# A four-layer network on one core: the 16-wide causal attentions in two exact parts of q and k, two heads in the row halves of TensorE

## The chip, the cores and the metric

The kernel runs on one core of a Trainium2 chip. The metric is the device time of one execution in microseconds (us), the median of several runs. It computes a network of four layers as one program: stages follow one another, each with its own blocks of code for TensorE (PE, with its weight loads shown as PEld), VectorE (DVE), ScalarE (ACT), GpSimd (POOL) and SyncE (SP, whose part here is to issue transfers).

## What is computed

Each layer is `x = x + attention(norm(x)) * silu(ffn(norm(x)))` on 4 x 1024 tokens of width 256, in float32. The change concerns the attentions of the second and third layer. Both have 16 heads of width 16 and are causal; the second layer rotates q and k first:

```python
q, k, v = (to_heads(q), to_heads(k), to_heads(v))      # (B, 16, 1024, 16)
q, k = _apply_rope(q, cos, sin), _apply_rope(k, cos, sin)
scores = jnp.einsum('bhqd,bhkd->bhqk', q, k) * scale
scores = jnp.where(causal, scores, jnp.finfo(scores.dtype).min)
attn = jax.nn.softmax(scores, axis=-1)
out = jnp.einsum('bhqk,bhkd->bhqd', attn, v)
```

The weights are drawn large (q's and k's are scaled by 8), so scores are large, and their rounding and the row maxima matter: the kernel multiplies q and k as sums of rounded parts.

## The kernel before

**Stages.** The two narrow attentions are the stages "a1" and "a2", both `narrow_attention_stage`; each stands behind a projection, "p1" (with rotation) and "p2", both `project_stage` with `parts=True`. In a trace, names begin with the stage's letter alone (`p_`, `a_`). On the time axis of the profiled execution p1 has 701 to 849 us, a1 853 to 1456, p2 1897 to 1974, a2 1979 to 2583.

**The projection** goes through eight half batches of 512 tokens. For each of J = 4 tiles (two of q, two of k) PE sums twelve matmuls (L416), ACT copies the result (L475), in p1 PE rotates and DVE combines (L518). Then the tile is split into three bf16 parts: ACT casts the high part (L458), DVE subtracts (L521), ACT casts the middle part (L462), DVE subtracts again (L524). SP stores all three to DRAM (`q_parts`, `k_parts`). The copies of V (L484) stand behind all casts on ACT.

**A unit** of the narrow attention is four heads (HG) of one batch: 16 units, NU = 4 in a round of the loop (`Fori(0, 3)`, then the last round written out). For each unit SP loads q and k so that the six pairs of parts, of 16 rows each, stand stacked on 96 partitions (`PART_PAIRS`): one bf16 matmul then sums all six products. Three further rows carry the negative row maximum in three parts against ones in `ks`: 99 rows. PE works a unit twice:

- *Scores* (`piece`, L1054, mask L1056): queries on partitions, keys in columns, 38 pieces of up to 512 columns a unit into two banks SC. DVE takes the maximum of each piece (L1197); then the unit's maxima are split, transposed by PE, copied, stored to `m_rows` and loaded back as the rows 96 to 98 of `qs`.
- *Transposed scores* (`step`, L1080, mask L1083) with the maxima subtracted, keys on partitions, into two tiles ST of 1024 columns (two banks each); ACT takes the exponentials (L1170, 22 a unit) into `pT`; PE multiplies by V and a column of ones (`values`, L1095) in the four column quarters, a head in each, into OT, of 1024 columns: key block by key block, each over all queries from the diagonal on. ACT copies OT (L1178), PE transposes it back (L1069), DVE divides (L1220).

**Order.** It is written out by hand. While PE does the steps of unit n, it weaves in the pieces of unit n + 1 from number LEAD = 14 on and the first 14 of n + 2, by the list `PIECES_AT` for each key block:

```python
for kb in range(QB):
    shared.append([])
    for _ in range(PIECES_AT[kb]):
        shared[kb].append(("piece", 1, LEAD + k) if k < NP - LEAD else ("piece", 2, k - (NP - LEAD)))
        k += 1
        if k == NP - LEAD + 4:
            shared[kb].append(("maxima", 1, 0))
```

A piece waits until DVE has used its bank (`sc_used`), a step until ACT has emptied its tile (`e_ready`), values until all exponentials of their key block are done (`e_ready`). The first unit's pieces stand ahead of the loop, with nothing beside them.

## Time and profile before

| | before |
|---|---|
| median of 3 runs | 4505.31 us (4503.14 to 4505.93) |
| span of the profiled execution | 4508.3 us |
| PE busy in it | 3632.4 us, 81% |
| DVE busy | 2219.4 us, 49% |
| ACT busy | 1696.1 us, 38% |
| POOL busy | 547.6 us, 12% |

The table is the page's head. The profiled execution's span stands 3 us above the median of the runs. Busy times are over the whole program of some twenty stages, so a share says little of one stage; windows and timelines of the two narrow attentions do. Granted clock 1.00 is 2.4 GHz, 0.50 is 1.2 GHz. A record of a matmul lasts from its first column in to its last result out, so successive records overlap; what a matmul costs PE is seen from the starts.

### The profile page before, as it was taken

How to read it: one execution, taken by the hardware profiler on the slowest of the kernel's cores; microseconds unless marked ns; L12 is line 12 of the kernel's file. 1: busy time of each engine (PE TensorE's matmuls, PEld its weight loads, DVE VectorE, ACT ScalarE, POOL GpSimd, SP SyncE). 2: the span in 40 equal slices, each digit the busy share in tenths (PEclk: the TensorE clock that was granted, in tenths of full speed). 3: DMA queues.
4: the chain of work that ended last, by engine and by line, in shares of the span. 5: the costliest groups of instructions: out<-in, count | busy, mean ns of one | idle time of the engine just before them, and what ended most of it. 6: DMA issues, size and time to landing. Idle time of an engine off the chain costs nothing. (4 is left out here: it accounts for less than half of the span.)

```text
span 4508.3 us, 67855 instructions
## 1 busy us (share of the span) xinstructions
PE 3632.4 (81%) x22248; PEld 2558.4 (57%) x22248; DVE 2219.4 (49%) x4112; ACT 1696.1 (38%) x2820; POOL 547.6 (12%) x382
## 2 busy tenths in 40 slices
PE   5798956699998545679999839936997999998978
PEld 4687844344443444544444326624666888887867
DVE  3233246677775640557777500035775666664201
ACT  3333324255555221345555502212323444443321
POOL 0011212300000000010000020021441111111210
PEclk9899977799999776779999959967998999999999
DMA  5321154734551133793455152255333222221145
GB/s 192 106 73 51 42 192 170 136 46 61 66 67 30 53 61 124 242 204 45 63 65 67 27 185 81 94 195 182 135 131 104 81 62 81 81 63 57 40 131 150
DMA packets 457627, 454.87 MB, mean 101 GB/s; under 512 B 103485, under 2 KB 377600, under 8 KB 455952
## 3 DMA queue, kind: packets, MB, share of 16 engines
q1 hardware_dynamic: 454352, 444.39, 37.4%
q0 software_dynamic: 3072, 7.83, 0.5%
q8 instruction: 121, 1.98, 0.2%
q14 instruction: 82, 0.67, 0.1%
HBM read 265.20 MB, written 187.48 MB: 100 GB/s over the span
## 5 line engine op out<-in xcount | busy, mean ns | idle before, releaser
L1197 DVE TENSOR_REDUCE a_pm<-a_SC 128x1 f32<-128x512 f32 (+3 forms) x1216 | 768.2, 660 | 260.2 <-PE a_SC L1056 148.2
L1170 ACT ACTIVATE a_pT<-a_ST 128x1024 f32<-128x1024 f32 (+3 forms) x704 | 583.5, 868 | 483.0 <-PE a_ST L1080 284.6
L1054 PE MATMUL a_SC<-a_ks,a_qs 96*128 96x512 bf16 (+3 forms) x1536 | 489.4, 349 | 87.2 <-DMA a_maskT<-in_maskT 51.3
L1080 PE MATMUL a_ST<-a_qs,a_ks 99*128 99x512 bf16 (+3 forms) x1536 | 420.4, 334 | 12.2 <-ACT a_pT L1170 7.6
L416 PE MATMUL p_Q<-p_x,p_w 128*128 128x512 f32 x1152 | 344.1, 444 | 88.9 <-DVE p_w L528 73.1
L693 PE MATMUL a_O<-a_v,a_pT 128*128 128x128 f32 (+1 forms) x2816 | 414.9, 294 | 0.0
L736 ACT ACTIVATE a_prob<-a_SC,a_nmax 128x1024 f32<-128x1024 f32 (+7 forms) x288 | 225.9, 784 | 495.3 <-DVE a_nmax L778 464.2
L1054 PEld LDWEIGHTS a_SC<-a_ks,a_qs 96*128 96x128 bf16 x1536 | 150.4, 100 | 415.4 <-DVE a_pm L1197 262.5
L693 PEld LDWEIGHTS a_O<-a_v,a_pT 128*128 128x128 f32 x2816 | 372.9, 192 | 11.6
L667 PE MATMUL a_SC<-a_kp,a_qp 128*128 128x512 f32 (+2 forms) x1344 | 348.2, 391 | 28.7 <-DVE a_kp L811 22.3
L416 PEld LDWEIGHTS p_Q<-p_x,p_w 128*128 128x128 f32 x1152 | 223.7, 197 | 187.7 <-issue 140.6
L1095 PE MATMUL a_OT<-a_pT,a_vp 128*32 128x512 f32 (+3 forms) x3072 | 327.3, 498 | 0.0
L778 DVE TENSOR_REDUCE a_nmax<-a_SC 128x1 f32<-128x1024 f32 (+7 forms) x288 | 232.3, 807 | 152.8 <-PE a_SC L670 79.7
L667 PEld LDWEIGHTS a_SC<-a_kp,a_qp 128*128 128x128 f32 x1344 | 234.2, 192 | 65.0 <-issue 32.6
L1080 PEld LDWEIGHTS a_ST<-a_qs,a_ks 99*128 99x128 bf16 x1536 | 150.8, 99 | 167.6 <-ACT a_pT L1170 49.6
L683 PE MATMUL a_T<-a_ident,a_prob 128*128 128x128 f32 x1408 | 205.0, 276 | 40.8 <-ACT a_prob L736 40.0
L545 POOL TENSOR_TENSOR p_tc<-p_qs,p_cos 128x512 f32<-128x512 f32 x128 | 170.8, 1340 | 475.0 <-ACT p_qs L475 474.4
L218 PE MATMUL n_S<-n_wo,n_oT 128*128 128x256 f32 x768 | 195.2, 418 | 25.3 <-ACT n_oT L243 25.3
L1083 PE MATMUL a_ST<-a_maskT,a_identb 128*128 128x128 bf16 x1024 | 212.2, 221 | 0.0
L1056 PE MATMUL a_SC<-a_mask,a_identb 128*128 128x128 bf16 x1024 | 211.1, 231 | 0.0
L1409 DVE TENSOR_TENSOR f_h<-f_U,f_sg 128x512 f32<-128x512 f32 x96 | 66.3, 691 | 270.1 <-ACT f_sg L1376 270.1
L218 PEld LDWEIGHTS n_S<-n_wo,n_oT 128*128 128x128 f32 x768 | 160.0, 211 | 57.2 <-ACT n_oT L243 25.7
(217 smaller groups left out, 5396.1 us busy)
## 6 DMA issues: line engine op xcount, KB each, us to landing
a_qs<-q_parts SPq DMA_DIRECT2D x192, 128.0 KB, 6.7
a_ks<-k_parts SPq DMA_DIRECT2D x192, 128.0 KB, 7.2
q<-p_fin SPq DMA_DIRECT2D x80, 256.0 KB, 2.0
xnT<-n_xnT SPq DMA_DIRECT2D x32, 512.0 KB, 2.9
p_xT<-xnT SPq DMA_DIRECT2D x32, 512.0 KB, 4.8
n_g<-g SPq DMA_DIRECT2D x32, 512.0 KB, 6.8
r_w<-in_re_w SPq DMA_DIRECT2D x16, 1024.0 KB, 8.6
a_q<-q SPq DMA_DIRECT2D x32, 512.0 KB, 4.1
```

The source lines that it names most:

```text
L218: last = pe.matmul(SP_[t // 2][:, t % 2, :], oT[:, t * o_chunks + c, :], wo[:, c, :], start=(c == 0), stop=(c == o_chunks - 1))
L416: last = pe.matmul(QP[j % 2][:], wt[a][:, c, j * P:(j + 1) * P], xs[b][:, u, c, :], start=term == terms[0], stop=term == terms[-1])
L667: last = pe.matmul(SC[k][:, lo:hi], q[:, u, h, c, qb * P:(qb + 1) * P], key[:, u, c, lo:hi], start=term == terms[0], stop=term == terms[-1 ...
L693: last = pe.matmul(O[k][:], pT[:, k, b, :], vt[:, u, b, :], start=(b == 0), stop=(b == nb[s] - 1))
L736: act.activation(prob[:, k, 0:nb[s] * P], SC[k][:, 0:nb[s] * P], ACT.Exp, bias=nmax[:, k:k + 1], accum_out=rsum[:, s % 4:s % 4 + 1]).then_ ...
L778: dve.tensor_reduce(nmax[:, k:k + 1], SC[k][:, 0:nb[s] * P], AX, ALU.max, negate=True).then_inc(m_ready, 1)
L1054: last = pe.matmul(bank, qs[0:KR, u, j, qb * P:(qb + 1) * P], ks[0:KR, u, j, lo:hi], start=True, stop=not diag)
L1080: last = pe.matmul(src[:, j - j0, lo:hi], ks[0:KR + NR, u, j, kb * P:(kb + 1) * P], qs[0:KR + NR, u, j, kb * P + lo:kb * P + hi], start=Tr ...
L1083: last = pe.matmul(src[:, j - j0, 0:P], identb[:], maskT[:], start=False, stop=True)
L1095: last = pe.matmul(OT[32 * j:32 * j + 32, lo:hi], vp[:, u % 2, kb, j, :], pT[:, kb % 2, j, lo - kb * P:hi - kb * P], start=(kb == 0), stop ...
L1170: act.activation(dst, src, ACT.Exp).then_inc(e_ready, 1)
L1197: dve.tensor_reduce(pm[:, j:j + nh, qb, lo // 512:lo // 512 + 1], src, AX, ALU.max).then_inc(sc_used, 1)
```

## The change

**Projection.** With `parts=True` a tile is split into two parts of the 4-byte type F32R (fp32r in what follows): ACT casts the high part, DVE subtracts once. The middle cast and the second subtraction are gone; the parts are 4 bytes wide in place of 2.

```diff
-            part = st.sb("part", [P, FS, 3, CH], BF16)
-            rest = st.sb("rest", [P, FS, CH])
+            part = st.sb("part", [P, FS, 2, CH], F32R)
...
-                    def mid(j):
-                        act.wait_ge(r1_ready, n * J + j + 1)
-                        act.copy(part[:, j, 1, :], rest[:, j]).then_inc(mid_ready, 1)
...
-                            dve.tensor_tensor(rest[:, j - 1], fin[:, j - 1], part[:, j - 1, 0, :], ALU.subtract).then_inc(r1_ready, 1)
-                        if parts and j >= 2:
-                            dve.wait_ge(mid_ready, m - 2 + 1)
-                            dve.tensor_tensor(part[:, j - 2, 2, :], rest[:, j - 2], part[:, j - 2, 1, :], ALU.subtract).then_inc(tile_ready, 1)
+                            dve.tensor_tensor(part[:, j - 1, 1, :], fin[:, j - 1], part[:, j - 1, 0, :], ALU.subtract).then_inc(tile_ready, 1)
```

**Narrow attention.** Three pairs of parts, 48 rows, and the maximum in two parts: 50 rows. Rows 0 to 49 hold heads 0 and 2 of a unit (t = 0), rows 64 to 113 heads 1 and 3 (t = 1), so that two matmuls use the two row halves of the array. SC is two tiles of two banks, one bank for each half (20 pieces a unit); ST is three single banks (40 exponentials a unit); OT is one bank. Steps go by query half h: four of queries 0 to 511, eight of 512 to 1023. Masks are added through half identities (`identh`), 128 and 64 columns. `pT` has three buffers, LEAD is 10, the pieces are spread over steps by a cost of columns, and the scores of step s + 1 stand ahead of the values of step s.

```diff
-PART_PAIRS = [(0, 0), (0, 1), (0, 2), (1, 0), (1, 1), (2, 0)]
+PART_PAIRS = [(0, 0), (0, 1), (1, 0)]
+RT = 2
+HS = HG // RT
+RH = P // RT
-NR = 3
-PIECES_AT = [3, 7, 6, 6, 4, 4, 4, 4]
-LEAD = 14
+NR = 2
+LEAD = 10
+MAXIMA_AFTER = 2
+HALF = 512
...
-        SC = [st.ps(f"SC{k}") for k in range(2)]
-        ST = [st.ps(f"ST{k}", (P, S)) for k in range(2)]
-        OT = st.ps("OT", (P, S))
+        SC = [st.ps(f"SC{k}", (P, RT, HALF)) for k in range(2)]
+        ST = [st.ps(f"ST{k}") for k in range(3)]
+        OT = st.ps("OT")
...
+                for x, s in enumerate(ss):
+                    for t in range(RT):
+                        rows = slice(t * RH, t * RH + KR)
+                        last = pe.matmul(bank_of(q)[:, t, x * w:(x + 1) * w], qs[rows, u, s, qb * P:(qb + 1) * P], ks[rows, u, s, lo:hi],
+                                         start=True, stop=not on_diag)
+                    if on_diag:
+                        for half in range(2):
+                            for t in range(RT):
+                                rows = slice(t * RH, (t + 1) * RH)
+                                last = pe.matmul(bank_of(q)[:, t, (x + 1) * w - P + half * RH:(x + 1) * w], identh[rows, half, :],
+                                                 maskh[rows, half, half * RH:P], start=False, stop=half == 1)
...
+            def scores(i, u, s, pair):
+                h, kb, lo, w, uses = steps[s]
+                mine = [(u * UB + ubase[s] + k, *uses[k]) for k in range(pair * RT, (pair + 1) * RT)]
+                for m, _, _ in mine:
+                    pe.wait_ge(e_ready, i * NE_ + (former(m) + 1 + HELD))
...
+                        pairs = [("scores", k) for k in range(len(steps[nxt[2]][4]) // RT)] if nxt else []
+                        work = pairs[:1] + [("values", 0)] + pairs[1:]
```

The first round is written out ahead of the loop as well, and SP's loads wait for the memset of the ones rows of their unit:

```diff
+        def loop(eng, body):
+            body(0, True, True)
+            with eng.Fori(1, units // NU - 1) as i:
+                body(i, False, True)
+            body(units // NU - 1, False, False)
...
-            pool.memset(ks[KR:P], 1.0).then_inc(ones_set, 1)
+            for u in range(NU):
+                pool.memset(ks[RH // 2:RH, u].bitcast(F32), 1.0).then_inc(ones_low, 1)
...
+            for u in range(NU):
+                sp.wait_ge(ones_low, u + 1)
+                sp.wait_ge(ones_high, u + 1)
                 load_qk(0, u)
```

Each unit's q and k come by 24 transfers in place of 12, of the same bytes in all.

**How the order moves.** TensorE in a1, before, in a step late in a unit: pieces with their masks (L1054, L1056; a1_SC0 and 1 are the two banks), the values of one key block, then transposed scores with their masks.

```order
L1054 MATMUL a1_SC0<-a1_ks,a1_qs 128x512
L1056 MATMUL a1_SC0<-a1_mask,a1_identb 128x128
L1089 REGISTER_ALU
L1095 MATMUL a1_OT<-a1_pT,a1_vp 32x384 x4
L1050 REGISTER_ALU
L1054 MATMUL a1_SC1<-a1_ks,a1_qs 128x512
L1056 MATMUL a1_SC1<-a1_mask,a1_identb 128x128
L1050 REGISTER_ALU
L1054 MATMUL a1_SC0<-a1_ks,a1_qs 128x512
L1056 MATMUL a1_SC0<-a1_mask,a1_identb 128x128
L1080 MATMUL a1_ST1<-a1_qs,a1_ks 128x128
L1083 MATMUL a1_ST1<-a1_maskT,a1_identb 128x128
```

The same engine after, in steps of the second query half whose rows are 512 wide: L1078 is now the pieces (two matmuls, one for each row half), L1084 their masks, L1108 the transposed scores, L1130 the values.

```order
L1108 MATMUL a1_ST1<-a1_qs,a1_ks 128x512
L1108 MATMUL a1_ST2<-a1_qs,a1_ks 128x512
L1078 MATMUL a1_SC1<-a1_ks,a1_qs 128x512 x2
L1108 MATMUL a1_ST0<-a1_qs,a1_ks 128x512
L1108 MATMUL a1_ST1<-a1_qs,a1_ks 128x512
L1130 MATMUL a1_OT<-a1_pT,a1_vp 32x512 x4
L1078 MATMUL a1_SC0<-a1_ks,a1_qs 128x512 x2
L1084 MATMUL a1_SC0<-a1_maskh,a1_identh 128x128 x2
L1084 MATMUL a1_SC0<-a1_maskh,a1_identh 128x64 x2
L1108 MATMUL a1_ST2<-a1_qs,a1_ks 128x512
L1108 MATMUL a1_ST0<-a1_qs,a1_ks 128x512
L1078 MATMUL a1_SC1<-a1_ks,a1_qs 128x512 x2
```

What moved: a piece fills two banks with a pair of matmuls, the two banks of a transposed pair are refilled one pair after another, and between the values and the pair that follows them there stands one piece.

ScalarE in the first projection, before: the copies of Q (L475), high casts (L458) and middle casts (L462) ahead of V's copies (L484).

```order
L475 ACTIVATE p_qs<-p_Q 128x512
L454 REGISTER_ALU
L458 CAST p_part<-p_fin 128x512
L462 CAST p_part<-p_rest 128x512
L454 REGISTER_ALU
L458 CAST p_part<-p_fin 128x512
L462 CAST p_part<-p_rest 128x512 x2
L481 REGISTER_ALU
L483 ISA
L484 COPY p_v<-p_V 128x512
L483 REGISTER_ALU
L484 COPY p_v<-p_V 128x512
```

And after: L469 is the copy of Q, L455 the high cast, L476 the copy of V.

```order
L469 ACTIVATE p_qs<-p_Q 128x512
L451 REGISTER_ALU
L455 CAST p_part<-p_fin 128x512
L451 REGISTER_ALU
L455 CAST p_part<-p_fin 128x512
L473 REGISTER_ALU
L475 ISA
L476 COPY p_v<-p_V 128x512
L475 REGISTER_ALU
L476 COPY p_v<-p_V 128x512
```

The four middle casts are gone, and V's first copy stands right behind the last high cast.

## Rows read from the trace of the kernel before

**Rows 1.** The page's first part: busy time of each engine.
```profile
PE 3632.4 (81%) x22248; PEld 2558.4 (57%) x22248; DVE 2219.4 (49%) x4112; ACT 1696.1 (38%) x2820; POOL 547.6 (12%) x382
```

**Rows 2.** Windows: stretch: length, busy PE, PEld, DVE, ACT, POOL, clock, DMA share, GB/s.
```profile
870.00:910.00 40.00, 33.58 (x116) 10.18 (x116) 33.64 (x58) 0.00 (x0) 1.22 (x2) 0.50 1.03 123
...
974.10:1008.20 34.10, 32.91 (x268) 14.69 (x267) 26.38 (x49) 19.19 (x24) 0.61 (x1) 1.00 0.49 65
...
1053.50:1060.50 7.00, 6.95 (x32) 3.15 (x32) 3.31 (x5) 3.88 (x4) 0.00 (x0) 0.54 1.08 139
...
1901.00:1976.00 75.00, 66.86 (x373) 56.72 (x371) 48.75 (x70) 64.35 (x117) 0.00 (x0) 0.99 0.76 251
```

**Rows 3.** Timeline of PE: start, length, line, result<-sources, weights, columns, records, idle before.
```profile
940.60 0.22 PE L1056 MATMUL a_SC<-a_mask,a_identb 128*128 128x128 bf16 x1
940.75 0.85 PE L1095 MATMUL a_OT<-a_pT,a_vp 128*32 128x384 f32 x8
941.53 0.39 PE L1054 MATMUL a_SC<-a_ks,a_qs 96*128 96x512 bf16 x1
...
1102.12 0.22 PE L1056 MATMUL a_SC<-a_mask,a_identb 128*128 128x128 bf16 x1
1102.27 1.07 PE L1095 MATMUL a_OT<-a_pT,a_vp 128*32 128x512 f32 x8
1103.27 0.34 PE L1054 MATMUL a_SC<-a_ks,a_qs 96*128 96x384 bf16 x1
...
1104.05 0.38 PE L1080 MATMUL a_ST<-a_qs,a_ks 99*128 99x512 bf16 x1
1104.27 0.22 PE L1083 MATMUL a_ST<-a_maskT,a_identb 128*128 128x128 bf16 x1
1104.33 0.22 PE L1080 MATMUL a_ST<-a_qs,a_ks 99*128 99x128 bf16 x1
```

**Rows 4.** Waits, 940 to 1448: engine, line, for whom: total us, times, longest.
```profile
PEld a_SC L1054 <- DVE a_pm L1197: 99.9, 185, 0.8
```

**Rows 5.** Timeline of PE in other stages, and groups by line of weight loads.
```profile
757.01 3.01 PE L416 MATMUL p_Q<-p_x,p_w 128*128 128x512 f32 x12 [0.38 <-PE p_V L427]
...
3508.83 0.39 PE L667 MATMUL a_SC<-a_k,a_q 128*128 128x128 f32 x2
3509.05 0.22 PE L670 MATMUL a_SC<-a_mask,a_identb 128*128 128x128 bf16 x1
...
L1080 PEld LDWEIGHTS a_ST<-a_qs,a_ks 99*128 99x128 bf16 x506 | 49.7, 99 | 47.2 <-ACT a_pT L1170 10.8 <-issue 4.4
...
L416 PEld LDWEIGHTS p_Q<-p_x,p_w 128*128 128x128 f32 x179 | 32.7, 188 | 13.5 <-issue 5.2 <-ACT p_qs L475 1.6
```

**Rows 6.** Groups by shape: count, busy us, mean ns, idle before by releaser.
```profile
L778 DVE TENSOR_REDUCE a_nmax<-a_SC 128x1 f32<-128x1024 f32 x32 | 39.2, 1225 | 70.6 <-PE a_SC L667 70.6
L1197 DVE TENSOR_REDUCE a_pm<-a_SC 128x1 f32<-128x512 f32 x252 | 164.8, 687 | 45.1 <-PE a_SC L1054 27.0 <-PE a_SC L1056 12.4 <-DVE a_on L1220 2.1
...
L1170 ACT ACTIVATE a_pT<-a_ST 128x1024 f32<-128x1024 f32 x77 | 76.7, 1024 | 46.2 <-PE a_ST L1083 39.5 <-PE a_ST L1080 6.1
L1170 ACT ACTIVATE a_pT<-a_ST 128x512 f32<-128x512 f32 x11 | 6.6, 597 | 17.0 <-PE a_ST L1083 17.0
```

**Rows 7.** Timeline of PE at a loop's branch back in the first narrow attention.
```profile
1195.80 0.39 PE L1054 MATMUL a_SC<-a_ks,a_qs 96*128 96x512 bf16 x1 [3.50 <-issue]
```

**Rows 8.** First projection, ACT's timeline and DVE's group; second projection, ACT's group.
```profile
740.63 0.62 ACT L458 CAST p_part<-p_fin 128x512 bf16<-128x512 f32 x1 [1.40 <-DVE p_fin L518]
...
742.96 1.07 ACT L484 COPY p_v<-p_V 128x512 f32<-128x512 f32 x2
...
L524 DVE TENSOR_TENSOR p_part<-p_rest,p_part 128x512 bf16<-128x512 f32 x32 | 23.0, 719 | 0.7
...
L462 ACT CAST p_part<-p_rest 128x512 bf16<-128x512 f32 x32 | 19.9, 623 | 3.2 <-DVE p_rest L521 3.2
```

**Rows 9.** Timeline at the start of the first narrow attention.
```profile
853.10 13.75 POOL L1026 MEMSET a_ks<- 32x16384 bf16 x1 [10.76 <-POOLq L73]
```

More of the change, by code:

```diff
@@ new lines, in narrow_attention_stage, with step_cost, piece_cost @@
+        NS = len(steps)
+        ubase = [sum(len(x[4]) for x in steps[:s]) for s in range(NS + 1)]
+        UB = ubase[NS]
+        NE_ = NU * UB
+        diag = [kb * P >= h * HALF for h, kb, _, _, _ in steps]
+        HELD = len(ST)
+        AHEAD = 2 * NS
+        assert NS % NBUF == 0 and (NU * PU) % len(SC) == 0
+        def step_cost(s):
+            return sum(160 + len(ss) * steps[s][3] for _, ss in steps[s][4])
+        def piece_cost(p):
+            _, lo, hi, ss = pieces[p]
+            return 160 + RT * len(ss) * (hi - lo)
@@ new lines, in narrow_attention_stage @@
+        stream = [("piece", 1, LEAD + k) for k in range(NP - LEAD)]
+        stream += [("piece", 2, k) for k in range(MAXIMA_AFTER)] + [("maxima", 1, 0)]
+        stream += [("piece", 2, k) for k in range(MAXIMA_AFTER, LEAD)]
+        total = sum(piece_cost(p) for _, _, p in stream)
+        ends = [sum(step_cost((x + 1) % NS) for x in range(s + 1)) for s in range(NS)]
+        shared, seen = [[] for _ in range(NS)], 0
+        for e in stream:
+            at = next(s for s in range(NS) if ends[s] * total > seen * ends[-1])
+            shared[at].append(e)
+            if e[0] == "piece":
+                seen += piece_cost(e[2])
@@ L1040, in _, with body @@
+            def body(i, first, more):
+                for u in range(NU):
+                    if u + 1 < NU or more:
+                        values_in(*ahead_of(i, u, 1))
+            values_in(0, 0)
+            loop(pool, body)
         @block.tensor
         def _(pe):
-            pe.sem_inc(av_ready, 2)
+            pe.sem_inc(av_ready, AHEAD)
             pe.wait_ge(consts_in, 64)
             def piece(i, u, p, q):
-                qb, lo, hi, j0, nh = pieces[p]
+                qb, lo, hi, ss = pieces[p]
@@ new lines, in first_step, with body @@
+            def first_step(i, u):
+                pe.wait_ge(m_loaded[u % 2], (i * (NU // 2) + u // 2 + 1) * (16 * RT))
+            def body(i, first, more):
+                for u in range(NU):
+                    n, n_ahead = i * NU + u, followers(u, more)
+                    q = seq(i, u, first, more)
+                    for s in range(NS):
+                        if s + 1 < NS:
+                            nxt = (i, u, s + 1)
+                        else:
+                            nxt = (*ahead_of(i, u, 1), 0) if n_ahead else None
+                        pairs = [("scores", k) for k in range(len(steps[nxt[2]][4]) // RT)] if nxt else []
+                        work = pairs[:1] + [("values", 0)] + pairs[1:]
+                        mine = events(s, n_ahead, before(u, first))
+                        if nxt and nxt[2] == 0:
+                            first_step(nxt[0], nxt[1])
+                        for k, (kind, x) in enumerate(work):
+                            if kind == "values":
+                                values(i, u, s)
+                            else:
+                                scores(*nxt, x)
+                            for what, a, p in mine[len(mine) * k // len(work):len(mine) * (k + 1) // len(work)]:
+                                if what == "piece":
+                                    piece(*ahead_of(i, u, a), p, q)
+                                elif what == "maxima":
+                                    maxima_transpose(n + 1, q)
+                                else:
+                                    out_transpose(n + a, p, q)
+                                q = q + 1
@@ L1144, in _ @@
             for p in range(LEAD):
-                if p == LEAD // 2:
+                if p == MAXIMA_AFTER:
                     maxima_transpose(0, NP + p)
-                piece(0, 1, p, NP + p + (p >= LEAD // 2))
-            pe.wait_ge(ones_set, 3)
-            early_steps(0, 0)
-            def body(i, more):
-                for u in range(NU):
-                    unit(i, u, more)
-            with pe.Fori(0, units // NU - 1) as i:
-                body(i, True)
-            body(units // NU - 1, False)
+                piece(0, 1, p, NP + p + (p >= MAXIMA_AFTER))
@@ L1187, in _, with body @@
+            def body(i, first, more):
+                for u in range(NU):
+                    for s in range(NS):
+                        if s + 1 < NS:
+                            exps(i, u, s + 1)
+                        elif followers(u, more):
+                            exps(*ahead_of(i, u, 1), 0)
+                        if s in (3, NS - 1):
+                            copy(i * NU + u, 0 if s == 3 else 1)
+            exps(0, 0, 0)
+            loop(act, body)
         @block.vector
```

420 lines of the change are left out of this document (195 added, 225 removed).

## The prediction

> **What bounds the kernel now.** I first read the page's head for the size of things (PE is busy 81% of the span [rows 1]) and then the windows of the two narrow attentions, which the change rewrites. A steady unit (four heads of one batch) takes 34.1 us, and in it PE is busy 32.9 us, DVE 26.4, ACT 19.2, at a granted clock of 1.00 [rows 2]. So PE ends last in a unit, but a busy PE in these records includes time after a matmul's last column, so I go by starts in the timeline. There a 512-column bf16 matmul is followed by the next after 0.22 us and a 128-column mask after 0.06; the eight value matmuls of 512 columns (four instructions, side by side in the column quarters, with two records each) hold PE for 1.09 us (from 0.06 after the start of the mask ahead to the next start), those of 384 columns for 0.87, and by the same slope those of 256 and 128 for 0.65 and 0.43 [rows 3]. The work of a unit: scores and transposed scores are 2 x (18432 + 4096 of masks) = 45056 columns x 0.43 ns = 19.4 us; values 6 x 1.09 + 2 x (0.87 + 0.65 + 0.43) = 10.4; nine transposes of 128 columns and 4 bytes at 0.11 [rows 5], 1.0. That is 30.8, so PE waits about 3.3 us a unit, mostly for the maxima that free a bank (99.9 us in 185 waits over 15 units, counted at the weight loads, so in part covered) [rows 4].
>
> **The change, part by part.** Units first (32 of them), then what surrounds them.
>
> *Scores in two row halves.* The columns stay, but two heads run in one pass, so 48 pairs a unit (24 of 512 columns, 8 each of 384, 256, 128) take the place of 96 matmuls, if the halves overlap. No row shows row halves at work; the column quarters do overlap (eight of 512 columns within a record of 1.07 us, where one alone has 0.39) [rows 3]. fp32r matmuls follow each other after (3.01 - 0.39)/11 = 0.24 us at 512 columns, of which I take 0.23, as one change of weights in the group shows a gap, and two of 128 columns hold PE for 0.22 (3508.83 to 3509.05), 0.11 each; between lie 256 and 384, 0.12 and 0.17 [rows 5]. Pairs: 24 x 0.23 + 8 x 0.17 + 8 x 0.12 + 8 x 0.11 = 8.7 us. Bounds: 8.7, and 17.4 if the halves don't overlap. I take 8.7, since the quarters are the nearest row.
>
> *Masks.* 32 groups of two pairs (128 and 64 columns). Columns alone are 0.08 us; the next fp32r load may be exposed behind them, since two 128-column fp32r matmuls stand 0.11 apart where bf16 ones stand 0.06. I take 0.14, 4.5 us in all (bounds 0.10 and 0.20: 3.2 and 6.4).
>
> *Values and transposes.* The same twelve groups, 10.4 us. The nine full transposes now stand among half-array matmuls, so each of the three visits changes the array's division twice: 6 x 0.09 (the gap ahead of the values: 0.15 from the mask's start in place of 0.06 [rows 3]) + 1.0 = 1.5. Fifteen times a group of fp32r begins behind such a change with an exposed load of about 0.09: 1.4. That is the difference between the bf16 weight loads' 99 ns in the record and the 188 of the 4-byte ones [rows 5]. A rule speaks against the change here: the Trainium skill (TensorE: Matmul & The Clock Gate, section "Weight-path perf modes") says that the fast weight load is on when there are 128 weights and the type is not FP32. The 99 and 188 ns agree, and the change gives the faster one up; were each of the 96 score loads exposed by their difference of 0.09, the unit would be 8.6 us dearer, by the rule and these rows. PE's own work: 8.7 + 4.5 + 10.4 + 1.5 + 1.4 = 26.5 us, 4.3 less than now.
>
> *DVE* gets 20 maxima over two banks in place of 38. A 1024-column maximum takes 1.225 us, a 512-column one 0.69 [rows 6]; 768 lies between, 0.96. The 20 are 2 of 512, 14 of 1024 and 4 of 768 columns: 1.4 + 17.1 + 3.8 = 22.4, less 20 x 0.05 of overlap, plus about 3 for the unit's maxima, copy and normalising: 24.4. ACT gets 40 exponentials in place of 22: 18432 x 0.83 ns (from 0.597 and 1.024 us) + 40 x 0.08 (what is left of the fixed part when they overlap, an estimate) + 1.0 for two copies of 512 columns [rows 6] = 19.5. Neither exceeds 26.5.
>
> *A new wait.* With three banks a pair of transposed scores may start only when the first exponential of the pair before is done, and the values of a step only after both. From the end of a 512-column pair: 0.16 until its result is there (0.39 - 0.23), 0.60 for the exponential, 0.05 for each of two signals = 0.86 us, in which PE has one score piece (0.23 to 0.4): about 0.5 idle; the next pair takes 0.24, and the values wait until 0.86 + 0.50: another 0.26. That is 0.75 in each of the five or six steps whose rows are 512 wide, about 4 us, some of which falls on waits for DVE that exist anyway. Queued behind this wait on PE are the next piece, so DVE, and the next unit's maxima. Waits per unit: 3.3 if it costs nothing, 7.3 if all is added; I take 6.0, as ACT's slack in such a step (2.5 us against 4 x 0.5) is small. A unit then takes 26.5 + 6.0 = 32.5 us (bounds 29.8 and 33.8): 1.6 less. 28 x 1.6 + 4 x 1.5 (the last two of a stage have few pieces) = **51 us less**.
>
> *Loop.* Each stage now branches back twice, and each time PE stands some 3.5 us for issue [rows 7], with the clock low in the 7 us behind it (0.54 [rows 2]) although PE's work then is hardly stretched; against a unit's 34.1 the branch costs 5 us in all, an estimate of mine between 3.5 and 3.5 + half of 7. With the first round written out one branch is left: 2 x 5 = **10 less** (bounds 0 and 12).
>
> *Projections.* In the first, ACT is done with the last cast of the high part at 741.25 and goes to the copies of V only at 742.96, having waited for the middle part: 1.7 us sooner without it, and DVE has four subtractions of 0.72 less, 2.9 us [rows 8]. I take 2.6, between the two and nearer DVE's, x 8 = **21 less** (bounds 14 and 30). In the second, ACT is busy 64 of 75 us and loses 19.9, PE with 67 becomes the bound, and the DMA share of 0.76 grows with 4/3 of the part bytes [rows 2, 8]: **4 less** (bounds 0 and 7).
>
> *Start of a stage.* SP's first loads now wait for a memset of a 32 x 2048 part (13.75 us for 16384 columns in the trace, so 1.7 for 2048 [rows 9]); nothing covers that: 2 x 2 = **4 more**. The loads keep their bytes and are 24 a unit in place of 12, while PE's and DVE's work on the first unit shrinks (bounds -8 and +8).
>
> Sum: -51 - 10 - 21 - 4 + 4 = -82. The profiled execution's span is 4508.3 us, 3 above the median of the runs; from the median of 4505.3 that gives **4423 us**.
>
> **The rivals.**
>
> *The clock falls (slower than before).* While the first unit's maxima are made, PE waits for DVE between pieces; it streams 31232 columns in 40 us, 26 us of columns at 1.2 GHz, and the granted clock stays at 0.50 throughout; after 3.5 us of nothing it fell as well [rows 2]. A steady unit now streams 27 us of columns in 34.1 and keeps 1.00. The new one has 19 (7.7 + 2.6 + 7.7 + 1.0) in 32.5, unevenly: in the narrow diagonal steps much of PE's time is loads and waits. If the clock falls there, the columns take twice as long: 26.5 + 19 = 45.5 of work and less waiting, about 49 us, 16.5 more. The gain of 82 is gone once 82/(32 x 16.5) = 16% of the units' time runs at the lower level; with a third it is 4423 + 176 = 4599. For it speaks that waits are spread over every step; against it that 1.00 holds now in stretches where PE waits for DVE. Chance 0.28.
>
> *The halves overlap only in part (the change doesn't do all it says).* If the two halves' weight loads go one after the other, no pair takes less than 0.22 us (8 x 0.05 + 8 x 0.105 + 8 x 0.11 = 2.1 more) and each mask group 0.17 more (5.4): 7.5 x 32 = 240, 4663; with no overlap at all 4770. Against it: eight quarter matmuls, each with a load of its own, fit into one 1.07 us group [rows 3]. The Trainium skill (TensorE: Matmul & The Clock Gate, "Measured speedup vs the span model") gives 3.07x for four row tiles; taken as the same loss for two, pairs and masks would be 3.9 us dearer, 4548 by an estimate from that page. Chance 0.13.
>
> *The wait for the exponentials is covered.* If it falls wholly on waits for DVE that are there anyway, a unit takes 29.8 us: 4423 - 32 x 2.7 = 4337. DVE's 24.4 us allow it; that all three engines must then mesh without loss speaks against. Chance 0.10.
>
> **How the numbers follow.** Forecast 0.49, rivals 0.28, 0.13 and 0.10. Of the forecast's own bounds (4340 to 4490) nearly all is faster by more than 0.2% (9 us, about what a measurement of this kernel can tell from none): 0.46; with 0.10 of the last rival and 0.04 of mild cases of the first, faster 0.60. Within 0.2%: 0.05. Slower: 0.35. The range goes from 4340 up to 4640, which leaves out the heavier part of the first two rivals and the fastest tail.
>
> **What would show it.** In the profile after: pairs of L1078 and L1108 that start within some 10 ns; 26 to 27 us of PE work and a unit of 32 to 33 us; the longest wait of PE for ACT's exponentials, not for maxima; DVE's 1024-column maxima at 1.23 us; the granted clock at 1.00 in 940 to 1400. Wrong would be: a granted clock of 0.5 inside units, pairs that start 0.2 us apart, a first projection whose half batches are no shorter.

## The result and the profile after

The changed kernel takes **4559.9 us** (median of 4 runs, 4544.7 to 4584.1) against 4504.2 of the kernel before: ratio 1.0133, 95% interval 1.0103 to 1.0164. It is slower by 56 us where 82 less were forecast. The time lies inside the range given, and on the other side of no change. The runs of the kernel before differ by 5 us, those of the changed one by 39, and they go with the mean granted clock: 4544.7 us at 0.884, 4558.7 at 0.880, 4561.1 at 0.882, 4584.1 at 0.873.

The first part of the page after, which answers to [rows 1], and the granted clock in 40 equal slices of the span, in tenths; behind it the same line of the page before:

```profile
span 4542.9 us, 70825 instructions
...
PE 3562.1 (78%) x24296; PEld 2573.0 (57%) x24296; DVE 2117.6 (47%) x3418; ACT 1706.3 (38%) x3328; POOL 534.8 (12%) x388
...
PEclk9899978699988776878999859967999999999999
```

```profile
PEclk9899977799999776779999959967998999999999
```

PE, DVE and ACT together have no more to do than before. In five of the twelve slices of the two attentions (8 to 13 and 18 to 23) the clock's digit is one lower: in 8, 12, 13, 19 and 23. To see where, each attention is cut at ACT's second copy of OT in each unit. Times in us, with the granted clock where it isn't 1.00:

| | a1 before | a1 after | a2 before | a2 after |
|---|---|---|---|---|
| first maximum to first transposed scores | 39.6 (0.50) | 39.8 (0.50) | 39.8 (0.50) | 42.5 (0.50) |
| steps of the first unit | 36.0 (0.92) | 49.5 (0.64) | 36.0 (0.92) | 46.6 (0.70) |
| the next 13 units | 453.5 | 464.6 | 453.7 | 459.1 |
| the last two | 52.9 | 66.9 | 52.6 | 70.9 |
| behind them | 1.6 | 2.1 | 1.6 | 2.1 |
| sum | 583.5 | 623.0 | 583.7 | 621.2 |

Against this stands the first projection, 163.7 us before and 136.0 after; the second has 99.7 and 99.2. In the profiled executions that is 39.5 + 37.5 - 27.7 - 0.5 = 48.8 more; the span grew by 34.6, as untouched stages were 14 us quicker this time (from profile to profile they take 3060 to 3076 us in all).

Windows of the changed kernel (columns as in [rows 2]): the stretch ahead of the steps, the first unit, a unit at full clock, the unit with the branch (the jump back to the start of the loop), one in which the clock fell, the last.

```profile
844.50:884.30 39.80, 26.59 (x169) 14.21 (x167) 32.26 (x34) 0.00 (x0) 1.22 (x2) 0.50 0.96 122
884.30:933.80 49.50, 43.22 (x339) 19.60 (x339) 22.85 (x26) 23.71 (x46) 0.61 (x1) 0.64 0.11 21
1108.20:1141.60 33.40, 29.29 (x333) 14.21 (x333) 23.65 (x29) 20.73 (x43) 0.62 (x1) 1.00 0.48 66
1176.60:1220.90 44.30, 32.85 (x333) 15.56 (x334) 23.74 (x29) 20.83 (x43) 0.61 (x1) 0.88 0.35 52
1254.40:1295.30 40.90, 37.83 (x333) 17.43 (x333) 23.92 (x29) 20.77 (x44) 0.62 (x1) 0.75 0.40 56
1429.60:1465.40 35.80, 30.02 (x204) 11.00 (x202) 1.36 (x4) 18.71 (x39) 0.00 (x0) 0.63 0.03 8
```

The same places of the kernel before: the first unit, the unit with a branch, the last.

```profile
910.60:946.60 36.00, 35.06 (x263) 15.54 (x264) 25.47 (x46) 18.98 (x24) 0.00 (x0) 0.92 0.01 2
...
1048.80:1088.70 39.90, 35.62 (x266) 16.04 (x265) 26.43 (x49) 20.90 (x26) 0.62 (x1) 0.91 0.43 56
1428.80:1452.90 24.10, 22.45 (x184) 8.42 (x184) 1.30 (x5) 18.89 (x24) 0.00 (x0) 1.00 0.05 12
```

All units of the first attention as one stretch, before and after:

```profile
910.60:1452.90 542.30, 517.09 (x4120) 228.70 (x4120) 387.71 (x708) 309.90 (x385) 8.62 (x14) 0.99 0.38 52
```

```profile
884.40:1467.00 582.60, 500.94 (x5085) 238.78 (x5085) 346.97 (x412) 334.08 (x673) 8.61 (x14) 0.90 0.34 49
```

Two things are to be seen. A unit at full clock takes 33.4 us in the loop and 34.0 to 34.2 in the rounds written out, not 32.5: the rewriting takes nearly 4 us of busy time from PE and 0 to 0.7 from the unit. And wherever the clock is at 0.50 for a part of a unit, the unit is 1 to 7 us longer, the first and the last 11 to 16. Over all units the granted clock went from 0.99 to 0.90 (a2: from 0.99 to 0.91), though PE has less to do.

TensorE's timeline in such a full-clock unit answers to [rows 3] and [rows 5]:

```profile
1017.33 0.50 PE L1078 MATMUL a_SC<-a_ks,a_qs 48*128 48x512 f32 x2
1017.67 0.40 PE L1108 MATMUL a_ST<-a_qs,a_ks 50*128 50x512 f32 x2
1017.90 0.39 PE L1078 MATMUL a_SC<-a_ks,a_qs 48*128 48x512 f32 x2
1018.84 0.50 PE L1108 MATMUL a_ST<-a_qs,a_ks 50*128 50x512 f32 x2 [0.54 <-ACT a_pT L1188]
1019.27 1.07 PE L1130 MATMUL a_OT<-a_pT,a_vp 128*32 128x512 f32 x8
1020.27 0.50 PE L1078 MATMUL a_SC<-a_ks,a_qs 48*128 48x512 f32 x2
1020.60 0.27 PE L1084 MATMUL a_SC<-a_maskh,a_identh 64*128 64x128 bf16 x4
1020.70 0.49 PE L1108 MATMUL a_ST<-a_qs,a_ks 50*128 50x512 f32 x2
1021.01 0.41 PE L1078 MATMUL a_SC<-a_ks,a_qs 48*128 48x512 f32 x2
1021.25 0.28 PE L1084 MATMUL a_SC<-a_maskh,a_identh 64*128 64x128 bf16 x4
1021.95 0.50 PE L1108 MATMUL a_ST<-a_qs,a_ks 50*128 50x512 f32 x2 [0.42 <-ACT a_pT L1188]
```

A row with x2 is a pair of row halves. Its two matmuls overlap wholly: the pair at 1017.67 is followed by the next after 0.23 us, the price of one. But a pair that comes behind anything else (values, masks, a wait) has a record of 0.50 in place of 0.39, and where the next one has nothing to wait for, that starts 0.31 to 0.34 later. Masks cost 0.10 themselves (1020.60 to 1020.70), and the pair behind them 0.08 more (0.31).

### The profile page after: what moved, and what is told of

The parts are those of the page before. It is cut to its first block and busy times, and to the rows that moved or that the text cites. A ratio compares the mean times of both kernels' runs of the same rounds, so it can differ in the third digit from the quotient of the medians.

```text
span 4542.9 us, 70825 instructions
## 1 busy us (share of the span) xinstructions
PE 3562.1 (78%) x24296; PEld 2573.0 (57%) x24296; DVE 2117.6 (47%) x3418; ACT 1706.3 (38%) x3328; POOL 534.8 (12%) x388
## 5 line engine op out<-in xcount | busy, mean ns | idle before, releaser
L1226 DVE TENSOR_REDUCE a_pm<-a_SC 128x2 f32<-128x1024 f32 (+3 forms) x640 | 695.1, 1116 | 395.2 <-PE a_SC L1078 237.7
L1188 ACT ACTIVATE a_pT<-a_ST 128x512 f32<-128x512 f32 (+2 forms) x1280 | 642.0, 555 | 486.5 <-PE a_ST L1116 303.9
L1108 PE MATMUL a_ST<-a_qs,a_ks 50*128 50x512 f32 (+3 forms) x1536 | 334.9, 438 | 124.6 <-ACT a_pT L1188 94.7
L1078 PE MATMUL a_SC<-a_ks,a_qs 48*128 48x512 f32 (+3 forms) x1536 | 352.6, 464 | 89.9 <-DMA a_maskTh<-in_maskTh 51.9
L1130 PE MATMUL a_OT<-a_pT,a_vp 128*32 128x512 f32 (+3 forms) x3072 | 365.6, 551 | 26.4 <-ACT a_osb L1193 20.7
L1078 PEld LDWEIGHTS a_SC<-a_ks,a_qs 48*128 48x128 f32 x1536 | 160.1, 205 | 357.7 <-DVE a_pm L1226 170.1
L1108 PEld LDWEIGHTS a_ST<-a_qs,a_ks 50*128 50x128 f32 x1536 | 162.8, 202 | 216.3 <-ACT a_pT L1188 179.6
L672 PE MATMUL a_T<-a_ident,a_prob 128*128 128x128 f32 x1408 | 204.9, 276 | 35.3 <-ACT a_prob L725 34.4
L1361 PE MATMUL f_G<-f_x,f_wg 128*128 128x512 f32 x576 | 150.1, 397 | 42.7 <-DVEq L1454 39.6
L510 DVE TENSOR_TENSOR p_fin<-p_tc,p_ts 128x512 f32<-128x512 f32 x128 | 172.9, 1350 | 19.0 <-DVE p_ts L506 14.8
```

The lines of the kernel that those rows point to most:

```text
L672: last = pe.transpose(T[m % 2][:, b % 4 * P:(b % 4 + 1) * P], prob[:, k, b * P:(b + 1) * P], ident[:])
L1078: last = pe.matmul(bank_of(q)[:, t, x * w:(x + 1) * w], qs[rows, u, s, qb * P:(qb + 1) * P], ks[rows, u, s, lo:hi], start=True, stop=not o ...
L1108: last = pe.matmul(ST[m % len(ST)][:, x * w:(x + 1) * w], ks[rows, u, ss[x], kb * P:(kb + 1) * P], qs[rows, u, ss[x], lo:lo + w], start=Tr ...
L1130: last = pe.matmul(OT[32 * j:32 * j + 32, lo - h * HALF:HALF], vp[:, u % 2, kb, j, :], pT[:, s % NBUF, j // RT, j % RT, 0:w], start=(kb == ...
L1188: act.activation(dst, src, ACT.Exp).then_inc(e_ready, 1)
L1226: dve.tensor_reduce(dst, src, AX, ALU.max).then_inc(sc_used, 1)
```

## The experiments

**Does the clock make the loss?** first3: the pairs ahead of the loop three times.

```diff
+                    for r in range(rep):
+                        for t in range(RT):
...
-                piece(0, 0, p, p)
+                piece(0, 0, p, p, 3)
```

> The changed kernel, with every pair of score matmuls that stands ahead of the loop (30 pieces, while PE waits for DVE's maxima) issued three times into the same bank, the last one counting. Theory C (the clock): the loss sits where the granted clock is 0.50, above all in the first unit (94 to 97 us from the first maximum to the end of the first unit against 77 before). Denser work ahead of the steps brings the clock to 1.00 before them: that stretch falls to 75 to 82 us and the time by 30 to 40 us, to about 4525, though work is only added. Theory W (waits between engines): the added matmuls are work like any other; the stretch stays at 94 to 97 or grows by up to 10, the time is 4560 to 4580.

4579.8 us (ratio 1.018, 1.0154 to 1.0206): not faster than the changed kernel, and the time that theory W gave. Its windows of the stretch ahead of the steps and of the first unit:

```profile
845.90:892.70 46.80, 45.76 (x307) 32.25 (x309) 32.50 (x33) 0.00 (x0) 1.22 (x2) 0.50 0.82 101
892.70:932.40 39.70, 32.42 (x341) 15.74 (x337) 23.82 (x27) 23.73 (x46) 0.62 (x1) 0.89 0.14 26
```

The first unit fell from 49.5 to 39.7 us (a2: 46.6 to 39.9), at a clock of 0.89 in place of 0.64. The stretch ahead paid 7 us for it, since three matmuls at the lower level no longer fit beside a maximum. Both together take 86.5 us in place of 89.3, where theory C asked for at least 12 less.

That the added pairs brought the clock up is not shown by this, for the first unit's clock differs from execution to execution with nothing added ahead of it. It has 41.3 and 39.6 us in unroll (a1 and a2), 42.1 and 42.2 in midact, 47.9 and 51.5 in middve; these runs come below and leave that stretch as it is. Unroll's a1, then middve's a2:

```profile
890.00:931.30 41.30, 34.14 (x339) 16.59 (x339) 22.66 (x26) 23.69 (x46) 0.62 (x1) 0.85 0.13 25
```

```profile
2064.50:2116.00 51.50, 45.47 (x339) 21.17 (x339) 23.08 (x26) 23.86 (x47) 0.61 (x1) 0.60 0.11 20
```

What they do show is that the first unit's length goes with its clock: the same work takes 39.6 to 42.2 us at 0.82 to 0.90, 46.6 to 51.5 at 0.60 to 0.70. So its excess is the clock's for the most part.

dup2: every pair of transposed scores inside the loop twice.

> The changed kernel, with every pair of transposed-score matmuls inside the loop issued twice into the same banks, the second one counting: 4.3 us of PE work a unit added (24 x 0.18 us), and it stands between the wait for the exponentials and their result. Theory C: the clock stays at 1.00 through nearly all of the stage, the dips inside (11 us a stage), the cold last units (11 to 15) and part of the cold first one (10) go, and each unit grows by 2 to 4 us: in all 4540 to 4620, and not one unit below 0.97 of granted clock behind the first. Theory W: every unit grows by 4 us and nothing comes back: 4690.

4621.0 us (1.0254, 1.0237 to 1.0271). Units at full clock take 36.8 to 37.6, 3.5 more. In a2 every unit behind the first but the branch's and one (0.96) kept 1.00, and the last fell from 40.1 to 30.2; a1 still had falls (44.8 us at 0.77), and the first unit stayed at 52.1 in both. The price is theory C's upper end (4620); that no unit would be below 0.97 did not hold.

ends: the pairs ahead of the loop twice, and those of the transposed scores from the last two units on.

```diff
+                piece(0, 0, p, p, 2)
...
+                                scores(*nxt, x, 2 if not more and u >= NU - 2 else 1)
```

> The changed kernel with the score pairs ahead of the loop issued twice (three times warmed the clock, but took 7 us more there), and the pairs of transposed scores of the last two units issued twice. Theory C: the stretch up to the first step stays at 40 to 43 us, the first unit falls from 46.6 to 49.5 to about 40 us if the clock is up by then, the last from 36 to 40 to under 31: 25 to 35 us less than the changed kernel. If the first and the last unit are slow for another reason (transfers, the exchange with ACT alone), they stay within 3 us and the time is that of the changed kernel.

4536.9 us (1.0091, 1.0058 to 1.0124), 23 less than the changed kernel in the medians. The two intervals overlap (the changed kernel's begins at 1.0103), and of the 32 us by which the attentions of the profiled execution are shorter, 12 lie in the 13 middle units, which the edit does not touch. So the 23 us are not shown to come from the added work. The first units took 39.9 and 41.4 us, no less than unroll's.

The last unit is another matter. It took 35.8 us at 0.62 to 0.64 in both attentions of unroll, midact and first3, and 34.4 to 40.1 in the changed kernel and middve, with nothing added there. With its pairs doubled it took 32.9 (clock 0.90) and 30.2 (1.00) here, 33.9 and 30.2 in dup2, 30.2 twice in unends. In a2 of this run:

```profile
2562.60:2592.80 30.20, 24.32 (x248) 10.99 (x246) 1.36 (x4) 18.89 (x40) 0.00 (x0) 1.00 0.04 10
```

In the unit before it the doubling costs 4.0 us at full clock (35.1 in place of 31.1). By that price the last unit without doubling would take some 26 us at full clock, an estimate, where the kernel before has 24.2. Most of a1's loss of 11.6 us there is then the clock's, and about 2 are left; that these are the slower exchange between PE and ACT, with no pieces to hide it, was not tested alone.

**Where does it fall?** In the changed kernel nine falls inside the stages (away from the first unit, what follows the branch, and the last unit) stand 1.1 to 1.8, 14.0 to 14.3 or 24.2 to 24.3 us behind the unit's maxima transpose, and nowhere else. The midact and middve runs have the same attentions, and their falls away from those units stand at these places too (within 0.2 us), except one at 26.4; of the four in unroll's a2 one is far from them (19.3). One of the changed kernel's nine, by windows and PE's timeline:

```profile
1309.10:1312.50 3.40, 3.06 (x32) 1.44 (x28) 2.71 (x4) 2.49 (x5) 0.00 (x0) 1.00 0.00 0
1312.50:1315.90 3.40, 2.49 (x37) 1.40 (x29) 3.05 (x8) 1.04 (x3) 0.00 (x0) 1.00 0.15 39
1315.90:1319.30 3.40, 3.40 (x20) 1.10 (x20) 1.06 (x2) 1.17 (x3) 0.00 (x0) 0.50 0.06 14
```

```profile
1314.09 0.36 PE L1078 MATMUL a_SC<-a_ks,a_qs 48*128 48x256 f32 x2
1314.29 0.26 PE L1084 MATMUL a_SC<-a_maskh,a_identh 64*128 64x128 bf16 x4
1314.39 0.48 PE L1108 MATMUL a_ST<-a_qs,a_ks 50*128 50x512 f32 x2
1314.80 0.33 PE L1091 MATMUL a_SC<-a_ident,a_nb 128*128 128x128 f32 x1
1315.88 0.68 PE L1078 MATMUL a_SC<-a_ks,a_qs 48*128 48x384 f32 x2 [0.75 <-DVE a_pm L1226]
```

Narrow pieces of the unit after the next, the maxima transpose, a wait for DVE; then the clock is down. The two other places are the turn from one unit to the next and from one query half to the other: narrow steps, short values, waits for the exponentials. In the kernel before each head's columns go through PE one after another, at such places too, and the clock stayed. That the thinness of these places is what brings the clock down is read from where the falls stand; the next two runs tried it and did not bear it out here.

pad: a zero matmul ahead of most waits for ACT.

```diff
+            def pad(cols):
+                pe.matmul(OT[:, 0:cols], zz[0:RH, 0:P], zz[0:RH, P:P + cols], start=False, stop=False)
```

> The changed kernel with one more matmul (bf16, 512 columns, weights of zero, 64 rows, summed into OT, so that nothing changes there) ahead of the wait of most pairs of transposed scores: 15 or so a unit, 0.21 us each, 3.2 us of PE work a unit, placed where PE would wait for ACT (0.4 to 0.8 us a time). Theory C (what is lost is the granted clock, and it falls because PE streams too little between its waits): the dips inside the stages (11 to 15 us each) and part of the cold first and last units go, and a unit at full clock grows by no more than 1.5 us (33.5 to 35): 4500 to 4560, and hardly a unit below 0.97. Theory P (the dips come at set times, by the loop or by transfers, whatever PE streams): the dips stay, each unit grows by 1 to 3 us: 4590 to 4650.

4653.9 us (1.0356, 1.0300 to 1.0413). At full clock a unit takes 35.1 to 36.3. Falls became more frequent, and nearly all of them 15 to 16 us behind the maxima transpose: the turn of the unit, where OT is closed and no pad can stand. Theory C's fewer falls did not come; the time is just above theory P's 4590 to 4650, which asked for as many falls as before and not for more. That they came because the turn stayed as thin as it was is an explanation, not shown.

fill: PE work added at the three places only, by the lines below and two zero matmuls of 512 columns ahead of each maxima transpose.

```diff
+                for z, (m, t, ss) in enumerate(mine):
                     pe.wait_ge(e_ready, i * NE_ + (former(m) + 1 + HELD))
+                    for _ in range(2 if z == 0 and s in (0, 1, 2, 4, 5) else 0):
+                        pe.matmul(ST[m % len(ST)][:, 0:w], ks[0:KR + NR, u, ss[0], kb * P:(kb + 1) * P],
+                                  qs[0:KR + NR, u, ss[0], lo:lo + w], start=True, stop=True)
```

> The changed kernel with added PE work only where the clock was seen to fall: for steps 0, 1, 2, 4 and 5 of a unit the first matmul of a pair is issued twice more, between the wait for its own bank and the wait for its partner's (so while PE waits for ACT anyway), and two zero matmuls of 512 columns stand ahead of each maxima transpose (where PE waits for DVE). About 3 us of PE work a unit. Theory T (the clock falls behind a few thin stretches of the unit: 1 to 2, 14 and 24 us after the maxima transpose): the falls at these places go, the dips inside a stage sink from 11 to 15 us to under 5, units at full clock stay within 0.5 of 33.4 to 34.1: 4525 to 4545. Theory R (the falls come at random or by something outside PE): as many dips as before, 4555 to 4600.

4594.2 us (1.0186, 1.0161 to 1.0211). In a2 every steady unit but the branch's kept 1.00; in a1 three fell slightly (0.91 to 0.95). But a unit takes 35.7 to 36.0, 2 us more and not 0.5, and the unit with the branch 54. The time is in theory R's range (4555 to 4600). a2 is as theory T says, but in each of a1's three units the clock fell 14.9 us behind the maxima transpose (in one also at 1.2), at the turn of the unit, though work had been added there. So the places are known, and what decides whether the clock falls at them stays open.

**The loop.** unroll: the rounds written out.

```diff
-            with eng.Fori(1, units // NU - 1) as i:
+            for i in range(1, units // NU - 1):
                 body(i, False, True)
```

> The changed kernel with the rounds of both narrow attentions all written out, so that no engine branches back inside them. The unit with the branch now takes 44.3 and 40.7 us where its neighbours take 33.4 to 34.1, 10.4 and 6.8 more. If the branch is what costs this, both go: 17 us less, about 4545. If the cost is one of code to be loaded (or of the clock, low for another reason), it comes back elsewhere, and the time stays within 8 us of the changed kernel's.

4532.1 us (1.0072, 1.0055 to 1.0089), 28 less, and clear of the changed kernel's interval. In a1 each of the 13 middle units has 34.0 to 34.4 us at 1.00, and the stage 594.3 in place of 623.0. So even with no fall inside, this attention takes 11 us more than the one before, in its first and last unit. In a2 four units behind the first fell (37.7 to 39.6 us at 0.82 to 0.91) with no branch near; the 13 middle ones take 461.5 us, no less than the changed kernel's 459.1, and the stage 612.6 in place of 621.2. The branch's own part is the 10.4 and 6.8 us of its unit. What makes up the rest of the 28 us was not separated; in the profiled execution the first units are 8.2 and 7.0 us shorter, at a higher clock.

beforeunroll: the same with the kernel before.

> The kernel before with the rounds of both narrow attentions written out on PE, ACT, DVE and SP. Each of its four branches has a unit of 38.6 to 39.9 us in place of 34.1, 10.3 us a stage. If the branch is what costs this: 20 us less, 4483, a ratio of 0.9955. If it is code that must be loaded either way, or the clock low for another reason: within 5 us of before.

4490.8 us (0.9976, 0.9967 to 0.9985), 12 less; units of 34.2, attentions of 578.8 and 577.6, 5 to 6 less each and not 10: the first unit took 38.3 and 37.6 in place of 36.0. It is the fastest kernel here that does all the work.

unends: unroll and ends in one (the last unit alone doubled). all: fill with them.

> The changed kernel with the rounds written out (no branch inside the attentions), the score pairs ahead of the loop issued twice, and the pairs of the last unit issued twice. Each did its part alone (28 and 23 us in the medians). If the parts add up: 4505 to 4515, the first unit at 40 us, the last at 30 to 31.

> The two kernels above in one: rounds written out, ends warmed, fillers at the three thin places. If the parts add up, no dip inside the stages, all units at 34.0: 4490 to 4505, at or below the kernel before.

unends: 4512.5 us (1.0033, 1.0010 to 1.0055). all: 4578.9 (1.0177, 1.0161 to 1.0194), not 4490 to 4505. The first is in its range and the best form of the change found, and still slower than before; its last unit took 30.2 us in both attentions, its first 44.8 and 39.8. In the second the fillers took 2 us a unit again, and in a2 the clock fell once in every unit from the eighth on, at the turn.

**What holds a unit at 34 us?** exphalf: `bank[:, 0:w // 2]` for ACT. maxhalf: the same for DVE. bothhalf: both, rounds written out. Their outputs are partial, as their expectations say.

> The changed kernel with ACT's exponentials over only the first half of the columns of each (the other half of pT keeps ones). An exponential of a 512-column row falls from 0.60 to 0.38 us, ACT loses 7 to 8 us a unit. If the waits of a unit are for the exponentials, a unit at full clock falls from 33.5 to 30 to 31 us; if they are for DVE's maxima, it stays within 0.7 of 33.5.

> The changed kernel with DVE's maxima over only the first half of each head's columns in a piece (so the maxima are partial; the exponentials are scaled by 0.001 to stay finite, at the same cost). DVE loses 10 to 11 us a unit. If the waits of a unit at full clock (33.4 to 34.1 us) are for DVE's maxima, such a unit falls below 31.5. If they are for the exponentials (the forecast's new wait), it stays within 0.7 of 33.5.

> The changed kernel, rounds written out, with both ACT's exponentials and DVE's maxima over half of their columns (partial maxima, exponentials scaled by 0.001, the other half of pT holds ones). PE's own work in a unit at full clock was 25.4 us by starts (14.4 of columns, 11.0 of loads and changes), and the unit is 34.0. If waits for the two other engines make up the rest, such a unit falls to 27 to 29 us. If PE has costs of its own that the starts hide, it stays at 31 or more, where the exponentials alone left it (31.5).

One unit at full clock of exphalf (in the loop), of maxhalf (a window 0.4 longer than its shortest unit, 32.6, also in the loop) and of bothhalf, then of unroll, which has all its work and, like bothhalf, no loop:

```profile
1060.40:1091.90 31.50, 29.11 (x331) 14.20 (x331) 23.68 (x29) 13.08 (x44) 0.61 (x1) 1.00 0.50 71
```

```profile
997.00:1030.00 33.00, 28.80 (x329) 14.53 (x325) 14.55 (x28) 20.77 (x42) 0.61 (x1) 1.00 0.46 67
```

```profile
1110.20:1141.30 31.10, 28.80 (x330) 14.62 (x331) 14.71 (x29) 13.24 (x43) 0.61 (x1) 1.00 0.51 71
```

```profile
1170.00:1204.00 34.00, 29.21 (x331) 14.80 (x329) 23.71 (x29) 20.75 (x43) 0.62 (x1) 1.00 0.45 66
```

Like is compared with like here: 33.4 us in the loop and 34.0 where rounds are written out. Exponentials at half price take 1.9 us off (31.5 and 32.1), maxima 0.8 (32.6 and 33.2), both 2.9. The first just missed its 30 to 31, and the second is at the edge of what stood for waits on the exponentials (within 0.7 of 33.5): the waits are for both engines, more for ACT. The expectation for both together was 27 to 29, and it fell: with ACT and DVE busy less than half of the time PE still needs 31.1. PE's waits by releaser in bothhalf and in unroll, one unit each:

```profile
PEld a_ST L1110 <- ACT a_pT L1190: 3.7, 8, 0.7
PEld a_SC L1080 <- DVE a_pm L1229: 3.7, 6, 0.8
PE a_ST L1110 <- ACT a_pT L1190: 1.7, 7, 0.3
```

```profile
PEld a_ST L1108 <- ACT a_pT L1188: 4.8, 8, 0.9
PEld a_SC L1078 <- DVE a_pm L1226: 4.7, 6, 0.9
PE a_ST L1108 <- ACT a_pT L1188: 3.5, 8, 0.5
```

PE's own wait for ACT sinks from 3.5 to 1.7 only. So the 25.4 us of PE's own work in that expectation were too few: gaps over 0.15 us had been counted as waits, and the 0.3 behind a group of values, for one, is there in the kernel before too. By the prices of the timeline above (the forecast's sum, with 0.20 for a mask group and the pair behind it) it is 28.4, an estimate; the waits are then 5.6, of which 2.9 go with the length of the other engines' instructions.

pairsfirst: both pairs of a step ahead of the values (`work = pairs + [("values", 0)]`), rounds written out.

> The changed kernel, rounds written out, with both pairs of a step's scores ahead of the values of the step before (as written one stands ahead and one behind). The forecast put the new wait on the three banks of exponentials: a pair waits for the first exponential of the pair before, the values for both. With the values last, ACT has its next results sooner and PE waits for the bank with nothing in between: if the wait for the banks is the limit, a unit at full clock grows from 34.0 to 35 or more; if the values' wait is, it falls to 33 or less.

4743.0 us (1.0514, 1.0477 to 1.0551), units of 37.4 at 0.95 and 38.7 at 0.91, and none at full clock. A unit at 0.95 is 1.3 to 1.6 us longer than one at 1.00 in the changed kernel (34.7 to 35.0 for 33.4), so 37.4 stands for about 36 at full clock, an estimate, against 34.0. The wait for the banks is the limit, and the place of the values between two pairs is worth about 2 us a unit. Most of the 211 us over unroll goes with the clock, 0.74 and 0.73 over the two attentions.

**The first projection.** midact puts one cast by ACT back for each tile, middve one subtraction by DVE, both into spare buffers.

> The changed kernel with one more cast by ACT for each tile of q and k in the projections (the work of the middle part, into a spare buffer). The first projection lost 27 to 28 us by the change, where 21 was forecast from ACT's order and DVE's subtractions. If ACT's casts made it, the stage goes back by 20 or more of its 28 us; if it was DVE's second subtraction, it stays within 8 us of 136.

> The changed kernel with one more subtraction by DVE for each tile of q and k in the projections (into a spare buffer), as the second subtraction was before. The first projection went from 163.7 to 136.0 us by the change, and ACT's cast put back alone gave 6.2 of it. If DVE's subtraction (0.61 us each by the starts, 32 of them: 19.5 us) is the other part, the stage takes 152 to 158 us; if the gain came from the credits (four in place of two, so that DVE no longer waits for the stores) it stays within 5 us of 136.

V's stores leave SP once in a half batch; in the changed kernel:

```profile
725.29 0.37 SPq L383 DMA_DIRECT2D vn<-p_v  x1
...
738.88 0.39 SPq L383 DMA_DIRECT2D vn<-p_v  x1
...
752.48 0.37 SPq L383 DMA_DIRECT2D vn<-p_v  x1
```

That is 13.6 us, 17.4 before. With the cast it is 14.5, with the subtraction 15.6; the stage takes 142.2 and 149.1 us, the second short of the 152 to 158 expected. DVE's subtraction is 2.0 of the 3.8, ACT's cast 0.9. The last 0.9 was not separated: both together, the credits (four in place of two), or the granted clock, which in 720 to 780 stood at 0.91 before, at 1.00 after and in midact, and at 0.97 in middve.

## Why the prediction was wrong

**The likeliest case was the wrong one.** The forecast took the granted clock for 1.00 inside the units and gave the rival "the clock falls" a chance of 0.28. That rival is what happened. Its price held: half a unit low gives 16.5/2 = 8 us by the forecast, and 7 in the trace (40.9 us at 0.75). In the units the clock was 0.90 and 0.91, so 19% of their time was low, where it had been 3%; the rival breaks even at 16%. By its own sum, 19% gives 4423 + 0.19 x 528 = 4523 us; the next term is about what is missing to 4560. Its reason, fewer columns in the same time, is borne out in the last unit, where doubled pairs kept the clock up. In the middle ones it fits the places of the falls, but pad and fill added columns there, and falls stayed in pad and in fill's a1, so there it is not shown. Nor does a run take the row halves apart from the rest of the rewriting (three single banks for the exponentials, the new order), so which part of it thins PE's work is open too.

**Units (-51).** This term failed, by a second step. By rows: 33.4 to 34.2 us at full clock in place of 32.5, so 0 to 20 us gained in 28 units and not 45. The halves do overlap, at 0.23 us a pair: the second rival is out. Mis-sized was the mask group with the pair behind it. The forecast had 0.14 us for it; the trace has 0.10 for the masks and 0.08 to 0.11 for the pair behind them, 0.2 together, the upper bound it gave: 32 x 0.06 = 1.9 us. PE's own work is then 28.4 and not 26.5. The rule on the fast weight load (the Trainium skill, TensorE: Matmul & The Clock Gate, "Weight-path perf modes"), that it is on for 128 weights of a type other than FP32, agrees with this trace: the fp32r loads' records have 185 ns, the bf16 masks' 95. Whether the 0.08 to 0.11 are such a load that shows or the change from one kind of matmul to the other was not separated; a pair behind a long group of values pays it as well. That leaves 34.0 - 28.4 = 5.6 for waits, where 6.0 were forecast with the new one in them. The new wait's place and size held: the gaps ahead of a pair are 0.54 and 0.42 us in the timeline above, where about 0.5 was forecast, and pairsfirst lengthened them. Neither DVE nor ACT became the bound, as said.

**First and last unit.** The forecast counted the first unit like any other (1.6 less) and the last two at 1.5 less each, at full clock. The first unit cost 13.5 and 10.6 us more, the last two 14.0 and 18.3: three quarters of the loss in the attentions, and most of it at the lower level. The rows had the clock at 0.50 ahead of the steps [rows 2]; how it gets up again with half the columns, and whether it stays with no pieces beside the steps, was not asked.

**Loop (-10).** Nothing came of it in a1: two branches cost 5.8 and 4.5 us in a1 before, the one left 10.4, at a clock of 0.88 in that unit. In a2 it went from 10.3 in all to 6.8 (0.92). Without it the kernel takes 28 us less, without its two branches the one before 12.

**Projections (-21, -4).** The first gave 27.7, by DVE's subtraction above all, as forecast; the second 0.5. **Start (+4):** 0.2 and 2.7. The loads are 12 a unit in both kernels, 192 for q and 192 for k in all, and not 24 in place of 12 as was said: the three pairs of parts are loaded for each of the two row halves.

## What to carry to other kernels

Packing two small matmuls into the halves of the array shortens PE's work, and it also leaves PE with fewer columns to stream in the same time. Where PE also waits for other engines, ask of each narrow place, of the start and of the end whether the clock will stay, before counting the gain at the full one. Count the matmuls that stand behind another kind and price each: here 0.08 to 0.11 us on top of 0.23. Where the clock differs from execution to execution, compare units at the same clock, and look at several executions before crediting an edit with a better one. And price a loop's branch by the units around it, at the clock that they get.

## What was not expected of the hardware

- Two fp32r matmuls of 48 rows and 512 columns in the row halves start within one x2 record of 0.39 us and take the time of one, 0.23 us: no loss at all.
- The clock's falls stood at three set places of a 34 us unit, yet not in each unit: the same unit ran thirteen times in a row at 1.00 in unroll's a1 and fell four times in its a2, and in `all` a2 kept 1.00 for six units and lost it in each of the next ones.
- More PE work made a unit shorter: the last one took 30.2 to 33.9 us with its pairs doubled (ends, dup2, unends), 34.4 to 40.1 with nothing added there (changed kernel, first3, unroll, midact, middve). More work at other places went with more falls (pad).
